# Another order of the second layernorm of the last two quarters in a fused expert and feed-forward kernel

## The diff under test

It reorders entries in the lists of three engines and changes no instruction. On TensorE, `turn_y(4)` moves into piece 1 (between gate and up), `turn_y(5)` ahead of piece 2 and `turn_norm(4)` ahead of `down(0)`. On VectorE, the statistics of group 4 come ahead of the multiplication of piece 0, and those of group 5 stay behind `normalise(4)`, which moves ahead of them; `lo_norm(4)` comes ahead of `normalise(5)`. On ScalarE, three silus come first, then `hi_prod(0)`, the normalising and rounding of group 4, and only then `hi_prod(1)`; `hi_prod(2)` and `hi_prod(3)` come one place later too.

```diff
             silu(0)
             silu(1)
+            silu(2)
             hi_prod(0)
-            silu(2)
-            hi_prod(1)
             normalise(4, 0)
             normalise(4, 1)
+            hi_norm(4)
+            hi_prod(1)
             silu(3)
-            hi_prod(2)
-            hi_norm(4)
             normalise(5, 0)
             normalise(5, 1)
             silu(4)
-            hi_prod(3)
+            hi_prod(2)
             hi_norm(5)
             silu(5)
+            hi_prod(3)
             hi_prod(4)
...
             accumulate(STEPS - 1, left)
+            layernorm_stats(4)
             multiply(0)
-            layernorm_stats(4)
             multiply(1)
+            normalise(4)
             layernorm_stats(5)
-            normalise(4)
             multiply(2)
+            lo_norm(4)
             normalise(5)
             multiply(3)
-            lo_norm(4)
             multiply(4)
             lo_norm(5)
             multiply(5)
...
                     last = by_lo(dst, wfh[:, w], xl)
+                    if k == 1 and b == 0:
+                        turn_y(4)
                 last.then_inc(up_done, 1)
...
             gate_up(0)
             gate_up(1)
-            turn_y(4)
+            turn_y(5)
             gate_up(2)
-            turn_y(5)
             gate_up(3)
             gate_up(4)
             gate_up(5)
+            turn_norm(4)
             down(0)
-            turn_norm(4)
             down(1)
             gate_up(6)
             turn_norm(5)
```

## The computation

```python
x = x + xattn(layernorm(x), ctx, ids, proj_in, proj_out)   # 8 experts, relu, hidden 256
x = x + ffn(layernorm(x), w_gate, w_up, w_down)            # hidden 384, int32 weights / 127

# xattn: every expert on every token, weighted by the choices
h = relu(einsum('edi,bsi->bsed', proj_in, x))
o = einsum('eid,bsed->bsei', proj_out, h)
gate = einsum('bks,bkse->bse', weights, one_hot(ensembles, 8))
y = einsum('bsei,bse->bsi', o, gate)

# ffn
h = silu(x @ wg.T) * (x @ wu.T)
y = h @ wd.T
```

## Baseline

| what | before |
|---|---|
| time, median of 2 runs | 80.4 us (80.27 to 80.53) |
| the profiled execution's own time | 78.61 us |
| its span, first to last instruction | 76.7 us |
| PE (TensorE) busy | 70.5 us, 92% |
| DVE (VectorE) busy | 62.3 us, 81% |
| ACT (ScalarE) busy | 52.1 us, 68% |
| POOL (GpSimd) busy | 50.8 us, 66% |
| share of PE in the chain that ended last | 86% |
| granted TensorE clock from 59.2 to 74.0 us | 1.00 of full speed |

### One profiled run, no edit

How to read it: one execution, slowest core, us unless ns; L and a number is a source line. 1 busy time by engine, 2 the same in 40 slices (tenths; PEclk the granted TensorE clock), 3 DMA queues, 4 the chain that set the end, 5 groups by cost and what they waited for, 6 DMA issues and landing times.

```text
span 76.7 us, 1255 instructions
## 1 busy us (share of the span) xinstructions
PE 70.5 (92%) x363; PEld 59.6 (78%) x363; DVE 62.3 (81%) x140; ACT 52.1 (68%) x110; POOL 50.8 (66%) x57
## 2 busy tenths in 40 slices
PE   3973899999999999999999999999999999999960
PEld 2741877888888887688888888888889998899940
DVE  0496999999999899949779999898699797577770
ACT  6135468978798967398896474896853458899810
POOL 6087936999999959524164239967947568577800
PEclk9999569999999999999999999999999999999997
DMA  0999999920000000000000000000000000000224
GB/s 10 238 254 384 318 407 403 396 84 0 0 0 9 0 4 0 4 0 0 0 0 0 0 0 0 9 4 0 0 0 0 0 0 0 0 0 9 68 68 137
DMA packets 3030, 5.38 MB, mean 70 GB/s; under 512 B 336, under 2 KB 1104, under 8 KB 3024
## 3 DMA queue, kind: packets, MB, share of 16 engines
q1 hardware_dynamic: 3024, 5.31, 20.2%
HBM read 4.78 MB, written 0.52 MB: 69 GB/s over the span
## 4 chain that ended last, share of the span: by engine, by line
PE 86%; DMA 6%; SPq 2%; ACT 1%; issue 1%; DVE 1%
PE hid L713 14%; PE hid L717 13%; PE hid L714 13%; PE outp L717 11%; PE outp L713 11%; PE outp L714 11%; DMA we<-w_experts 6%; PE gate_ps L709 5%; PE tr_ps L669 2%; PE chl_ps L695 1%; PE chl_ps L713 1%; PE chl_ps L717 1%; SPq L240 1%; PE chl_ps L714 1%; PE tr_ps L686 1%; ACT weh L368 1%
## 5 line engine op out<-in xcount | busy, mean ns | idle before, releaser
L314 POOL TENSOR_TENSOR acc<-acc,gated 128x512 f32<-128x512 f32 (+1 forms) x16 | 20.0, 1248 | 10.5 <-DVE gated L561 10.5
L551 DVE SCALAR_TENSOR_TENSOR hl<-hid,hh 128x512 fp32r<-128x512 f32 x32 | 21.9, 686 | 4.3 <-ACT hh L409 3.7
L409 ACT ACTIVATE hh<-hid 128x512 fp32r<-128x512 f32 x32 | 19.1, 597 | 8.4 <-PE hid L717 7.4
L713 PE MATMUL hid<-nh,weh 128*128 128x512 f32 (+1 forms) x34 | 13.7, 404 | 0.4 <-ACT nh L396 0.4
L717 PE MATMUL hid<-nl,weh 128*128 128x512 f32 (+1 forms) x34 | 13.4, 394 | 0.0
L714 PE MATMUL hid<-nh,wel 128*128 128x512 f32 (+1 forms) x34 | 13.4, 393 | 0.0
L403 ACT ACTIVATE gbc<-gate_ps 128x512 f32<-128x512 f32 x16 | 9.6, 598 | 4.3 <-PE gate_ps L709 4.3
L269 POOL TENSOR_TENSOR wel<-we,weh 128x512 fp32r<-128x512 f32 (+1 forms) x10 | 10.7, 1086 | 2.5 <-ACT weh L368 2.4
L717 PE MATMUL outp<-hl,weh 128*128 128x512 f32 (+1 forms) x32 | 12.3, 383 | 0.0
L713 PE MATMUL outp<-hh,weh 128*128 128x512 f32 (+1 forms) x32 | 12.3, 383 | 0.0
L714 PE MATMUL outp<-hh,wel 128*128 128x512 f32 (+1 forms) x32 | 12.2, 383 | 0.0
(11 more groups left out here) (84 smaller groups left out, 139.1 us busy)
## 6 DMA issues: line engine op xcount, KB each, us to landing
we<-w_experts SPq DMA_DIRECT2D x8, 256.0 KB, 6.1
wf<-w_ffn SPq DMA_DIRECT2D x1, 576.0 KB, 8.2
cw<-ctx_kt SPq DMA_DIRECT2D x2, 256.0 KB, 6.0
ids<-ids_kt SPq DMA_DIRECT2D x2, 256.0 KB, 6.3
acc<-x_feat SPq DMA_DIRECT2D x1, 512.0 KB, 6.4
out_feat<-res SPq DMA_DIRECT2D x4, 128.0 KB, 1.7
xt<-x_tok SPq DMA_DIRECT2D x2, 128.0 KB, 2.2
xt<-x_tok SPq DMA_DIRECT2D x1, 256.0 KB, 5.2
```

What stands on the lines that cost most here:

```text
L314: nc.gpsimd.tensor_tensor(a, a, gated[:, n % 2, c], ALU.add).then_inc(acc_done, 1)
L409: nc.scalar.activation(hh[:, m % HR, :], hid[m % HB][:, :], ACT.Relu).then_inc(hh_ready, 1)
L551: nc.vector.scalar_tensor_tensor(out=hl[:, m % HR, :], in0=hid[m % HB][:, :], scalar=0.0, in1=hh[:, m % HR, :].bitcast(f32), op0=ALU.max, ...
L713: nc.tensor.matmul(dst, wh, xh, start=start, stop=False)
```

## On the chip

The edit cost 1.9% of the run time.

The changed kernel is slower: the ratio to the kernel before is 1.0192, with a 95% interval of 1.0133 to 1.0251, so about 1.5 us on a kernel of 79 us; whether it is more or less than 2% stays open. Over all runs the medians are 78.82 us before (10 runs) and 80.33 us after (11 runs). Some executions of either kernel are up to 3.4 us longer than its fastest one, so the ratio is taken from undisturbed executions of both. The 80.4 us that stood at the head of this document was the median of the first two runs of before.

What follows compares the result with a forecast made beforehand. TensorE was taken to bound the feed-forward stretch. Late roundings were to cost 0.35 + 0.4 + 0.3 = about 1.05 us, less a little for closing holes, giving 81.3 us, range 80.2 to 82.0 us.

Steps and rivals of the forecast that it cites:

- about 0.75 us of holes: TensorE's waits around the second layernorm of quarter 2, estimated at some 0.75 us, all that the change can win.
- The normalised tiles of quarter 2 are ready near 63.4: Turn of y 0.36 us sooner; xn ready near 63.4, before TensorE reaches the turn at about 63.97.
- The rounding of product 1 slips to 64.7: On ScalarE, from 62.36 to about 64.7; GpSimd's low part ready near 65.9, while TensorE wants it at 64.8.
- the way to a faster kernel: Strongest other case: TensorE finds product 1 and its low part in time, 79.7 us; faster by over 2% given 0.02.
- piece 6 ends 0.35 us later than before: On TensorE, down 1 ends near 66.05 and piece 6 near 66.8 against 66.43, though its own holes are gone.
- Product 2 costs about 0.4 us more: Rounded late on ScalarE in the same way as product 1, expected to cost about 0.4 us more.
- Product 3 costs about 0.3 us more: Rounded late on ScalarE in the same way as product 1, expected to cost about 0.3 us more.
- ScalarE stays behind: After product 1, ScalarE was to remain late, so products 2 and 3 are rounded late: about 0.4 and 0.3 us.
- ScalarE catches up by product 4: ScalarE's lateness was to last until product 4, with no further cost counted after product 3.
- A little comes back where later holes close: Unsized deduction from the about 1.05 us of delay at the end, for later holes that close.
- the sum: Delay at the kernel's end: 0.35 + 0.4 + 0.3 = about 1.05 us, less a little where later holes close.

## Looking back

### Why the prediction was right on the direction and short on the size

**What it forecast.** It forecast 81.3 us, 0.9 us over the 80.4 us of the first two runs of before, so a ratio of about 1.011. Measured were 80.33 us and a ratio of 1.0192 (1.0133 to 1.0251), about 1.5 us. The direction and most of the mechanism held; the price was too low. That 80.33 us lies near the lower end of the range of 80.2 to 82.0 us is partly luck: the 80.4 us that the loss was added to was 1.6 us above the median of before over ten runs (78.82), and the loss was 0.6 us too small.

**The main cause.** ScalarE's new list puts the rounding of three products behind entries of the second layernorm that become ready later than the product itself: product 1 behind the rounding of the norm of quarter 2, product 2 behind the normalising of quarter 3, product 3 behind the rounding of its norm. They are rounded 2.4, 1.8 and 1.7 us later. The first case is the plainest: ScalarE stood still for 0.94 us until 64.44 in front of the norm, while product 1 had been ready since 62.33. TensorE then missed products 1, 2 and 3 one after another. Shown by undoing: with ScalarE's old list in the changed kernel, 1.15 of the 1.37 us came back (15.94 to 14.79 us from the first feed-forward matmul to the last); with ScalarE's new list alone in the kernel before, 1.83 us were lost (14.57 to 16.40 us).

**Point by point.**

- TensorE is full and has only about 0.75 us of holes, all around the second layernorm of quarter 2; more can't be won. Not contradicted: the best order that ran (ScalarE's old list and VectorE's shift of quarter 3 ahead of the low part of quarter 2's norm) won 0.45 us.
- The normalised tiles of quarter 2 are ready near 63.4, and the turn runs at 63.97. Right: ready at 62.69 + 0.81 = 63.50 by the trace, turned at 64.02.
- The rounding of product 1 slips to 64.7, its low part is ready near 65.9. Right: 64.72, and 65.20 + 0.75 = 65.95 on GpSimd. With that the way to a faster kernel, that TensorE finds product 1 in time, was closed.
- Down 1 ends near 66.05, and piece 6 ends 0.35 us later than before. Too little: piece 6 began at 66.23, and the turn behind it at 66.94 against 66.43, 0.51 us later (0.54 with both traces set to the start of their feed-forward part).
- Product 2 costs about 0.4 us more. Piece 7 began at 67.86 - 59.20 = 8.66 us of the feed-forward part against 67.01 - 59.23 = 7.78, so 0.88 us late, 0.34 more than at the turn. Near enough.
- Product 3 costs about 0.3 us more. Too little: piece 8 began at 69.42 - 59.20 = 10.22 against 68.08 - 59.23 = 8.85 us, 1.37 late, 0.49 more.
- Products 2 and 3 are late because ScalarE stays behind. As far as this means that product 1's delay is carried on, it is wrong: with product 1 alone moved back, product 2 was still rounded 7.14 us behind piece 0, against 7.15 in the changed kernel. It is late by its own place in the list, behind a normalising that can't start before VectorE's shift.
- ScalarE catches up by product 4. Right: from 69.5 us on TensorE had no hole that it hadn't before.
- A little comes back where later holes close. Wrong: the delay was 1.37 us at piece 8 and 1.37 us at the last matmul.

**The step that failed** is therefore the size of two terms, the 0.35 us up to piece 6 and the 0.3 us for product 3, measured as 0.54 and 0.49 us. One thing that the sum left out is about as large as the whole gap of 0.32 us: a matmul that had to wait costs 0.22 us to the next start, not 0.12. It does so at 66.00 (next 66.23), 67.64 (next 67.86) and 69.19 (next 69.42), which is 0.3 us over three waits. For product 1 the sum counted the 0.12 us of a full stream. The 0.4 and 0.3 us for products 2 and 3 came without a working, so it can't be said what was short in them, and that 0.4 came out near the 0.34 is no proof of it.

**Why a single undo tells so little here.** The three late roundings hide each other. With product 1 alone moved back the distance fell by 0.48 us, with product 2 alone by 0.03, with both by 0.68, and with ScalarE's whole old list by 1.15. Product 3 alone was not moved back. With product 2 alone moved back, down 2 was on time and down 3 still got its last matmul at 9.98 us instead of 9.99, because product 3 hangs on the turn of quarter 3, and that on the late piece 6.

**A second cause, hidden by the first.** VectorE got `lo_norm(4)` ahead of `normalise(5)`. The former waits for ScalarE's rounding of quarter 2, so the shift of quarter 3 waits with it. With ScalarE's old list this cost 0.67 us (14.79 against 14.12 us with the two swapped back). In the changed kernel itself that swap was not run. There both causes met: ScalarE came to the normalising of quarter 3 at 65.38, without idle time ahead of it, just after VectorE had given the shift (65.20 and 0.15 us). With product 1 moved back ScalarE was free earlier, waited 0.29 us for the shift and started at the same 6.18 us behind piece 0. So product 1 alone did not move this entry, and by these times the swap alone could hardly have.

**What the other moves do.** The parts of TensorE and VectorE taken together depend on ScalarE's list: with the old list they cost 0.22 us (14.57 to 14.79), with the new list they save 0.46 us (16.40 to 15.94). Without VectorE's swap they win 0.45 us (14.57 to 14.12). So the earlier turns of y and the statistics ahead of the multiplication do no harm here. They are the part of the change that works. Which of these moves brings how much was not taken apart. Even in the best order the last matmul of down 1 starts 0.30 us behind its neighbour (64.23 to 64.53) instead of 0.12: GpSimd gives the low part of product 1 behind the reciprocal root of quarter 3, and that order was not tried.

**Entries in order.** With product 1 ready at 62.33, ScalarE idled from 63.50 to 64.44 in front of the norm's rounding, and with ScalarE's old list VectorE idled 1.06 us in front of the low part with the shift right behind it. The Trainium skill, "TensorE: Matmul & The Clock Gate", section "Architectural detail: the array is 16× 32×32, not 1× 128×128", says that ScalarE and VectorE work off their queues strictly in order. The traces agree.

### What to carry to other kernels

An entry that waits for another engine should stand in an in-order list behind all that is ready earlier and wanted soon. Before moving such an entry forward, look up when the engine that feeds it gets to it. Here TensorE's own list brought it to the turn of quarter 2 only at 64.02. So the norm of quarter 2 was rounded 5.24 us behind piece 0 with product 1 behind it, and 5.24 us with product 1 ahead of it: the place ahead won nothing for the norm and made product 1 late. And when several late inputs follow each other on one ring of engines, undo them together: two single undos gave 0.48 and 0.03 us, both together 0.68, and the whole list 1.15 us.

### What the runs showed of the hardware

A matmul that waits for its moving data costs more than its wait. Two rows of the timeline of weight loads (PEld) in the changed kernel, at the wait of down 1 for its low part:

```profile
66.00 0.19 PEld L717 LDWEIGHTS outp<-fl,wfh 128*128 128x128 f32 x1 [0.53 <-POOL fl L318]
66.11 0.19 PEld L713 LDWEIGHTS chl_ps<-nh,wfh 128*128 128x128 f32 x1
```

In a full stream the load of a matmul's weights starts 0.12 us ahead of the matmul: 66.11 for the matmul of 66.23. The load for the matmul that waited starts only at 66.00, together with it, although its weights had been in SBUF all along (the matmul of 65.18 used the same ones); only `fl` was missing. The next matmul starts 0.23 us later instead of 0.12.

The other profiled executions show the same. Over all eight, from 59 us on, 17 matmuls of 256 columns start together with their weight load, and the next one starts 0.22 or 0.23 us later in every case. Where the load starts 0.01 to 0.03 us ahead, the next start comes 0.19 to 0.22 us later, unless it waits itself. That is so also where the matmul had not waited, as behind each pair of turns (60.47 in the changed kernel, next 60.68). So what goes with the extra 0.1 us is the late load, whatever held it back; no run sets the load apart from the rest to prove it.

The Trainium skill, the same page, section "Step-by-step: what each phase is for", says that TensorE pulls weight loads ahead of matmuls in flight. The trace agrees for the stream (the load of 66.11 starts while the matmul of 66.00 runs), and shows no such pulling for a load that stands behind the program's wait, at 0.1 us each time.
